# Spreading the shifted image copies over partitions k + 4 i, and reordering the tensor engine's work ahead of the first taps

### Which function is being tuned?

```python
x = x + conv(gn(x), ...)        # gn: group norm over 32 groups of 8 channels
x = x + halo_attention(gn(x), ...)

def conv(v):                                   # v = gn(x)
    f = relu(cw @ v + conv_b)                  # 256 -> 64 channels, 1 x 1
    g = relu(cw @ mean_pixels(v) + conv_b)     # one value per image and channel
    K_img = g[:, :, None] * wk + kernel_b      # 25 taps; the same with wk2 for 9 dilated taps
    Wd = relu(k0 * K_img + k1 * K_img.mean(0) + kb)       # the mean is over all 16 images
    y1 = depthwise_5x5(f, Wd) + adap_bias                 # every image has its own taps
    y2 = depthwise_3x3_dilated(f, W2) + atrous_bias
    return fuse_w @ concat(y1, y2) + fuse_b    # 128 -> 256 channels
```

### Which lines change?

- **Copies.** Copy k of an image goes into partitions k, k + 4, ..., k + 124 instead of 32 k to 32 k + 31; `KROWS` is 128, and rows 3, 7, ... hold zero. The channels of f are permuted on the host (`perm`) so that `write_f(n)` is one DMA of 64 partitions instead of four of 16; the masks and `sel` are laid out to match, and semaphore counts fall from 64 to 16.
- **Zeroing.** POOL zeroes the whole of `fc[0]` and `fc[1]` (128 x 2452) after the scaled weights of batches 0 and 1, in place of the last 4 columns of each at the start. SP waits for it ahead of `copies(0)`.
- **Attention weights.** They and `sx` move out of `fc[1]` into `reg` behind the x slots; they are loaded behind x as before, without a wait.
- **POOL.** The scaled weights of the last batch also wait for that batch's pixel means (`s_gm`).
- **Order on PE.** The attention product moves ahead of the `g` product, the bias products behind it; the second half of `f_pair(5)` between the two spreads; `f_pair(6)` and `f_pair(7)` ahead of the taps of image 0.
- **Order on ACT.** The scaling into `at` moves behind `store_f(4)`; `store_f(5)` and `store_f(6)` stand between the last part of image 0's tap weights and the tap weights of image 1.
- **Order on SP.** `write_f(0)` to `write_f(3)`, both first copies, `write_f(4)` to `write_f(9)`; the later writes come behind `copies(n + 2)` one image later than before.

The diff, without the hunks that only turn a count of 64 into 16 or change a constant's size:

```diff
@@ -77,7 +77,7 @@
 
         xs = sb("xs", [128, N * NC2 * HW])
         fc = [sb(f"fc{b}", [128, COPY]) for b in range(2)]
-        reg = sb("reg", [128, 3072 + WALL])
+        reg = sb("reg", [128, 3072 + WALL + 96])
         yt = reg[:, 0:1024]
         y2 = [reg[:, 1024:2048], reg[:, 2048:3072]]
         wa = sb("wa", [128, WALL])
@@ -99,8 +99,8 @@
         yb, mixv = cst[:, COLS["yb"]], cst[:, COLS["mix"]]
         sel, mask16 = cst[0:64, COLS["sel"]], cst[0:64, COLS["mask16"]]
         wkc, bkc, onc, mask4 = (cst[0:KROWS, COLS[k]] for k in ("wk", "bk", "on", "mask4"))
-        wv, wot = fc[1][:, 0:512], fc[1][:, 512:1024]
-        sx = fc[1][0:64, 1024:1536].rearrange("p (n g v) -> p n g v", n=N, v=2)
+        wv, wot = reg[:, 3672:4184], reg[:, 4184:4696]
+        sx = reg[0:64, 4696:5208].rearrange("p (n g v) -> p n g v", n=N, v=2)
 
         sm = sb("sm", [128, 624])
         cut = [0]
@@ -202,26 +202,22 @@
             for n in range(N):
                 sp.dma_start(xs[:, n * NC2 * HW:(n + 1) * NC2 * HW].rearrange("p (c f) -> p c f", c=NC2),
                              x_v[:, n * NC2:(n + 1) * NC2, :]).then_inc(s_x[n], 16)
-            sp.wait_ge(s_fcz, 2)
             sp.dma_start(wv.rearrange("p (k c) -> p k c", k=2),
                          wkv[C:2 * C, :].rearrange("(k p) c -> p k c", p=128)).then_inc(s_attw, 16)
             sp.dma_start(wot.rearrange("p (k o) -> p k o", k=2),
                          wout_t.rearrange("(k p) o -> p k o", p=128)).then_inc(s_attw, 16)
-
             def write_f(n):
                 sp.wait_ge(s_fev, n // 2 + 1)
                 m = 64 * (n % 2)
-                for c4 in range(4):
-                    sp.dma_start(bass.AP(fd, n * IMG + c4 * SPLIT * SET, [[PLANE, GROUPS], [SET, SPLIT], [1, PLANE]]),
-                                 slots[n // 2][m + c4:m + c4 + 61:4, :].rearrange("p (h f) -> p h f", h=SPLIT)
-                                 ).then_inc(s_fw[n], 16)
+                sp.dma_start(bass.AP(fd, n * IMG, [[PLANE, CM], [CM * PLANE, SPLIT], [1, PLANE]]),
+                             slots[n // 2][m:m + CM, :].rearrange("p (h f) -> p h f", h=SPLIT)).then_inc(s_fw[n], 16)
 
             def copies(n):
-                sp.wait_ge(s_fw[n], 64)
+                sp.wait_ge(s_fw[n], 16)
                 if n >= 2:
                     sp.wait_ge(s_tap, 2 * (n - 2) + 2)
                 for k in range(3):
-                    sp.dma_start(fc[n % 2][32 * k:32 * k + 32, LEAD - k:LEAD - k + RUN],
+                    sp.dma_start(fc[n % 2][k:k + 125:4, LEAD - k:LEAD - k + RUN],
                                  bass.AP(fd, n * IMG, [[SET, 32], [1, RUN]])).then_inc(s_cp[n % 2], 16)
 
             def store_rows(n, r0, r1):
@@ -242,22 +238,19 @@
                 sp.wait_ge(s_inner, n + 1)
                 store_rows(n, IN0, IN1)
 
-            for n in range(6):
+            for n in range(4):
                 write_f(n)
+            sp.wait_ge(s_fcz, 2)
             copies(0)
-            write_f(6)
-            write_f(7)
-            sp.wait_ge(s_smm, 2)
-            sp.wait_ge(s_atm, 1)
             copies(1)
-            write_f(8)
-            write_f(9)
+            for n in range(4, 10):
+                write_f(n)
             for n in range(N):
                 if n + 2 < N:
                     copies(n + 2)
-                if n < 3:
-                    write_f(10 + 2 * n)
-                    write_f(11 + 2 * n)
+                if 1 <= n < 4:
+                    write_f(8 + 2 * n)
+                    write_f(9 + 2 * n)
                 if 6 <= n < 14:
                     whole(n - 6)
                 if n in (12, 13):
@@ -290,8 +283,6 @@
                 pool.wait_ge(s_pool, steps[0])
 
             pool.memset(minus_half, -0.5)
-            for b in range(2):
-                pool.memset(fc[b][:, RUN:COPY], 0.0).then_inc(s_fcz, 1)
             link(pool.memset(epsc, EPS))
             pool.memset(reg[:, 0:3 * FCH], 0.0).then_inc(s_zero, 1)
             pool.memset(own[:, :], 0.0).then_inc(s_zero, 1)
@@ -302,6 +293,8 @@
 
             def scaled_weights(k):
                 pool.wait_ge(s_rstd, k + 1)
+                if k == BATCHES - 1:
+                    pool.wait_ge(s_gm, BATCHES)
                 if k == 0:
                     pool.wait_ge(s_cw, 16)
                 if k >= 2:
@@ -314,6 +307,8 @@
             for k in range(BATCHES):
                 power(k)
                 scaled_weights(k)
+                if k < 2:
+                    pool.memset(fc[k][:, :], 0.0).then_inc(s_fcz, 1)
             pool.wait_ge(s_w0, 2)
 
             def taps(n):
@@ -434,8 +429,9 @@
             def taps(n):
                 act.wait_ge(s_pre, n)
                 if n == 1:
-                    act.wait_ge(s_fw[4], 64)
-                    act.wait_ge(s_fw[5], 64)
+                    act.wait_ge(s_fw[4], 16)
+                    act.wait_ge(s_fw[5], 16)
+                    act.wait_ge(s_smm, 2)
                 if n >= 2:
                     act.wait_ge(s_tap, 2 * (n - 2) + 2)
                 for c4 in range(4):
@@ -485,16 +481,17 @@
             x_sums(2, 2)
             for u in range(4):
                 x_sums(3, u)
-            for q in range(2, 6):
+            for q in range(2, 5):
                 store_f(q)
+            act.wait_ge(s_atm, 1)
+            act.activation(at[:, :], pf[0][:, 0:HALF], ACT.Copy, scale=1.0 / KEYS).then_inc(s_at, 1)
             act.wait_ge(s_p0, 1)
             for c4 in (3,):
                 ins = act.activation(wchannel(0, c4), taps_of(0), ACT.Relu, scale=mask4[:, c4:c4 + 1])
             ins.then_inc(s_w0, 1)
-            act.wait_ge(s_atm, 1)
-            act.activation(at[:, :], pf[0][:, 0:HALF], ACT.Copy, scale=1.0 / KEYS).then_inc(s_at, 1)
+            store_f(5)
+            store_f(6)
             taps(1)
-            store_f(6)
             store_f(7)
             for n in range(1, N):
                 if n + 1 < N:
@@ -775,27 +772,28 @@
             f_pair(4)
             groups(3)
             f_pair(5, (0,))
-            pe.wait_ge(s_gm, BATCHES)
-            for c in range(NC2):
-                mm = pe.matmul(px[:, 64:64 + N], cw[:, c, :], gm[:, c, :], start=(c == 0), stop=(c == NC2 - 1))
-            mm.then_inc(s_gmm, 1)
-            f_pair(5, (1,))
-
-            pe.wait_ge(s_sx, 1)
-            flat = fc[1][0:64, 1024:1536]
-            pe.matmul(px[0:KROWS, 0:64], sel, flat[:, 0:64], start=True, stop=True).then_inc(s_smm, 1)
-            pe.wait_ge(s_sx, 2)
+            pe.wait_ge(s_attw, 32)
             pe.wait_ge(s_fev, 4)
-            pe.matmul(pf[0][0:KROWS, HALF + 64:HW], sel, flat[:, 64:512], start=True, stop=True).then_inc(s_smm, 1)
-            for c in range(NC2):
-                pe.matmul(pt0[:, 96 + c:97 + c], fw[:, 128 * c:128 * (c + 1)], yb, start=True, stop=True)
-            shifts(3)
-            pe.wait_ge(s_attw, 32)
             for c in range(NC2):
                 for e in range(NC2):
                     mm = pe.matmul(pf[0][:, C * c:C * (c + 1)], wv[:, C * e + 128 * c:C * e + 128 * (c + 1)],
                                    wot[:, C * e:C * (e + 1)], start=(e == 0), stop=(e == NC2 - 1))
             mm.then_inc(s_atm, 1)
+            pe.wait_ge(s_gm, BATCHES)
+            for c in range(NC2):
+                mm = pe.matmul(px[:, 64:64 + N], cw[:, c, :], gm[:, c, :], start=(c == 0), stop=(c == NC2 - 1))
+            mm.then_inc(s_gmm, 1)
+            shifts(3)
+            for c in range(NC2):
+                pe.matmul(pt0[:, 96 + c:97 + c], fw[:, 128 * c:128 * (c + 1)], yb, start=True, stop=True)
+            pe.wait_ge(s_sx, 1)
+            flat = reg[0:64, 4696:5208]
+            pe.matmul(px[0:KROWS, 0:64], sel, flat[:, 0:64], start=True, stop=True).then_inc(s_smm, 1)
+            f_pair(5, (1,))
+            pe.wait_ge(s_sx, 2)
+            pe.matmul(pf[0][0:KROWS, HALF + 64:HW], sel, flat[:, 64:512], start=True, stop=True).then_inc(s_smm, 1)
+            f_pair(6)
+            f_pair(7)
 
             def taps(n, h):
                 i = 2 * n + h
@@ -865,10 +863,7 @@
                         group_product(k)
                     if n == when + 1:
                         attention(k)
-                if n == 0:
-                    f_pair(6)
-                    f_pair(7)
-                else:
+                if n >= 1:
                     fuse(n - 1, 0)
                     fuse(n - 1, 1)
             fuse(N - 1, 0)
@@ -890,7 +885,7 @@
     for c4 in range(4):
         for ph in range(4):
             for e in range(6):
-                p = 32 * (e // 2) + 8 * c4 + 2 * ph + e % 2
+                p = 4 * (8 * ph + 4 * (e % 2) + c4) + e // 2
                 mask4[p, c4] = 1.0
                 for r in range(2):
                     for rho in range(4):
@@ -904,11 +899,11 @@
     row = np.arange(128)
     sel = np.zeros((128, KROWS), np.float32)
     mask16 = np.zeros((128, GROUPS), np.float32)
-    for ch in range(CM):
-        mask16[ch, ch // 4] = 1.0
```

(12 more changed lines are left out.)

8 lines of the change are left out of this document (4 added, 4 removed).

### What did one profiled run look like?

The page is one execution under the profiler, slowest core; times in us unless marked ns, Lnnn a source line. Parts: engine busy times, 40 slices in busy tenths (PEclk is TensorE's granted clock), DMA queues, the critical chain, the costliest instruction groups (busy, mean ns, idle before and its releaser), DMA issues.

```text
span 204.0 us, 3894 instructions
## 1 busy us (share of the span) xinstructions
PE 162.2 (80%) x1376; PEld 101.3 (50%) x1376; DVE 151.0 (74%) x342; ACT 126.4 (62%) x241; POOL 89.0 (44%) x139
## 2 busy tenths in 40 slices
PE   0001696966597999999999999999999999999430
PEld 0000322322256375676586676586586587584330
DVE  0198948888492418989989789899789899799930
ACT  2667469989346264775695585695495695444520
POOL 8802305050508304124337557328857417527530
PEclk9999999999999999999999999999999999999955
DMA  6999999999499999999637679996999998972997
GB/s 207 406 410 409 410 408 410 409 395 252 132 192 206 229 212 224 220 223 209 147 77 176 136 258 210 309 289 159 322 291 239 280 339 209 335 276 112 381 358 282
DMA packets 24466, 54.82 MB, mean 269 GB/s; under 512 B 2560, under 2 KB 14592, under 8 KB 22912
## 3 DMA queue, kind: packets, MB, share of 16 engines
q1 hardware_dynamic: 24032, 54.14, 87.5%
q10 hardware_dynamic: 416, 0.44, 0.9%
HBM read 32.78 MB, written 21.79 MB: 268 GB/s over the span
## 4 chain that ended last, share of the span: by engine, by line
PE 64%; SPq 26%; DMA 3%; issue 2%; ACT 1%; DVE 1%; POOL 1%; DVEq 0%; ACTq 0%
PE pt L819 29%; PE pf L831 28%; SPq L203 14%; SPq L215 9%; PE pf L757 3%; DMA fc<-fd 3%; PE px L856 3%; SPq L208 2%; PE px L845 1%; ACT junkt L455 1%; POOL cw L398 1%; SPq L224 0%; SPq L206 0%; DVE xs L182 0%; DVEq L66 0%
## 5 line engine op out<-in xcount | busy, mean ns | idle before, releaser
L458 ACT ACTIVATE junkt<-xs,sm 128x1024 bf16<-128x1024 f32 x31 | 35.6, 1149 | 37.7 <-DVE xs L672 37.7
L831 PE MATMUL pf<-reg,cst 128*128 128x512 f32 x128 | 58.8, 603 | 0.0
L672 DVE SCALAR_TENSOR_TENSOR xs<-pf,cst,xs 128x1024 f32<-128x1024 f32 x31 | 39.5, 1273 | 7.0 <-PE pf L831 7.0
L418 ACT ACTIVATE wa<-xs 128x1024 bf16<-128x1024 f32 x28 | 29.3, 1053 | 10.3 <-DMA xs<-x_dram 10.3
L654 DVE STREAM_TRANSPOSE reg<-pt 128x512 f32<-128x512 f32 x32 | 23.0, 717 | 17.1 <-PE pt L819 14.1
L831 PEld LDWEIGHTS pf<-reg,cst 128*128 128x128 f32 x128 | 23.0, 190 | 24.9 <-issue 24.4
L329 POOL TENSOR_TENSOR pre<-cst,sv 96x512 f32<-96x512 f32 x15 | 15.8, 1056 | 43.7 <-ACT wa L442 19.6
L819 PEld LDWEIGHTS pt<-fc,wa 96*64 96x64 f32 x512 | 27.8, 136 | 7.1 <-issue 5.3
L819 PE MATMUL pt<-fc,wa 96*64 96x128 f32 x512 | 29.8, 274 | 1.4 <-DMA fc<-fd 1.4
L819 PEld LDWEIGHTS pt<-fc,reg 96*64 96x64 f32 x512 | 27.9, 136 | 5.9 <-issue 5.9
L819 PE MATMUL pt<-fc,reg 96*64 96x128 f32 x512 | 29.7, 273 | 0.0
(11 more groups left out here) (102 smaller groups left out, 130.8 us busy)
## 6 DMA issues: line engine op xcount, KB each, us to landing
xs<-x_dram SPq DMA_DIRECT2D x16, 1024.0 KB, 18.6
fc<-fd SPq DMA_DIRECT2D x48, 306.0 KB, 5.3
out_dram<-xs SPq DMA_DIRECT2D x10, 1024.0 KB, 6.1
out_dram<-xs SPq DMA_DIRECT2D x12, 256.0 KB, 4.6
out_dram<-xs SPq DMA_DIRECT2D x6, 512.0 KB, 3.6
fd<-own SPq DMA_DIRECT2D x40, 76.5 KB, 5.6
fd<-reg SPq DMA_DIRECT2D x24, 76.5 KB, 4.6
cst<-columns_dram ACTq DMA_DIRECT2D x1, 304.0 KB, 4.3
```

Of the source, the lines that this page charges most:

```text
L418: act.activation(junkl[m % 2], plane(n, c), func, scale=scale, accum_out=dst).then_inc(s_xs, 1)
L458: act.activation(junk[m % 2], plane(n, c), ACT.Square, bias=nwb[:, c:c + 1], accum_out=accq[:, 1, m:m + 1]).then_inc(s_sq, 1)
L672: dve.scalar_tensor_tensor(out=plane(n, c), in0=pf[c][:, :], scalar=fb[:, c:c + 1], in1=plane(n, c), op0=ALU.add, op1=ALU.add, accum_out=r ...
L831: mm = pe.matmul(pf[c][:, h * HALF:(h + 1) * HALF], fw[:, 128 * c:128 * (c + 1)], y2[n % 2][:, h * HALF:(h + 1) * HALF], start=True, stop= ...
```

### How long did it take before?

| | us |
|---|---|
| median of the three runs shown | 208.08 |
| the profiled execution | 205.92 |
| its span, from the first to the last instruction | 204.0 |
| PE busy | 162.2 (80% of the span) |
| DVE busy | 151.0 (74%) |
| ACT busy | 126.4 (62%) |
| POOL busy | 89.0 (44%) |

### What did the forecast say?

PE's own work was taken to bound the kernel after 62.75 us; closing two waits (3.43) less a new hole (0.95) gives 2.48, by the chain 2.70: 205.92 - 2.70 = 203.2 us, range 202.3 to 206.0.

### Faster or slower?

New time over old: 0.984, so faster.

The changed kernel takes 205.01 us at the median of 20 runs (202.68 to 207.36), the kernel before 207.15 us in the 20 runs beside it. The ratio is 0.984, with a 95% interval of 0.981 to 0.987; disturbed runs are left out of it, nine of the changed kernel's 20 among them (206.0 to 207.4 us), so it isn't the quotient of the two medians, which is 0.990. That is a gain of 1.6%, within the 2% that count as no change. The forecast was 203.2 against a profiled execution of 205.92, a ratio of 0.987. The profiled execution of the changed kernel took 203.09 us, 2.83 less than that of before; 2.70 were forecast.

The account below looks back on a forecast made before the run.

Parts of the forecast that it names:

- new hole ahead of it: PE idle between the bias products' end at 55.99 and the first spread at 56.94: 0.95 us.
- Both holes: PE's old waits, 2.07 us for `gm` ahead of the `g` product and 1.36 us for copies ahead of the taps, go.
- The bound of 203.6: Forecast's upper bound, if the first spread L786 comes no earlier than before: gain 2.7 - 0.32 us.
- The memset: POOL's zeroing after batch 1, 2.11 us, beside DVE's L565: taken as nothing; rival that it holds DVE, 205.3 us, 8 in 100.
- The 128 rows: 128 rows instead of 96 in TensorE's weight loads and POOL's multiply: taken to cost nothing.
- The copies of image 2, the thin place: Copies between image 0's taps and image 2's taps have 7.28 us; no hole was taken.
- the rival's hole of 0.3 to 1.4 us: Image 2's copies come late, being no faster than before: 203.5 to 204.6 us, 8 in 100.
- ACT had the image-1 weights ready as forecast (68.0): ACT, after pair 6's evacuations, finishes image 1's weights at 68.0, needed at 70.5.
- The last `gm` step: POOL's last-batch multiply waits for `gm`, so DVE's L565 isn't held and `gm` comes about 0.87 us earlier.
- Issuing a write of 512 pieces: SP's issue of one write, near 1.1 us by slope; 3.3 if in proportion to the pieces.
- The landing: Image 2's copies: median landing 5.4 us plus issues of 2.23 make 7.6; a hole of 0.3 us if no faster.
- The rival "no gain": PE's wait moves instead of going, if ACT's evacuations and weights come 5.2 us late: 205.9 us, 10 in 100.

Follow-up runs that it names:

- m1: Changed kernel with a POOL addition that reads two operands in place of the memset behind batch 1; executed once, span 202.7 us against 201.2.
- u1: Changed kernel with each copy put back into 32 neighbouring partitions (96 rows); median 203.66 us, ratio 0.9793 to the kernel before.
- u3: Changed kernel with pairs 6 and 7 put back behind the taps of image 0; median 207.21 us, ratio 1.0018 to the kernel before.
- a2: Kernel before with only the attention product moved behind the first half of pair 5; median 209.09 us, ratio 1.0099.
- b7: Changed kernel with 12 extra matmuls in PE's waits, pair 5's second half ahead of the first spread, pair 2 evacuated earlier; median 200.57 us, ratio 0.9681.
- a1: Kernel before with only pairs 6 and 7 moved ahead of the taps of image 0; median 206.62 us, ratio 0.9939.
- a3: Kernel before with both PE edits (pairs 6 and 7 ahead, attention product early), nothing of the DMA part; median 205.22 us, ratio 0.9864.
- w2: Kernel before with 12 extra, unused matmuls in PE's waits; median 208.08 us, ratio 1.0021.
- b5: Changed kernel with 12 extra matmuls, POOL's `gm` wait in every batch, pair 5's second half ahead of the first spread; median 202.13 us, ratio 0.9730.
- w1: Changed kernel with 12 extra, unused matmuls in PE's waits; median 202.21 us, ratio 0.9786 to the kernel before.

### Why was the prediction right?

By its own steps, in us of the profiled execution:

| step | predicted | after |
|---|---|---|
| pair 5's first half begins | 50.84 | 51.14 |
| attention product | 52.56 | 53.00 |
| `g` product | 54.53 | 54.84 |
| first spread | 56.94 | 56.92 |
| new hole ahead of it | 0.95 | 0.69 |
| second half of pair 5 | 57.26 | 57.29 |
| second spread | 58.98 | 59.15 |
| pairs 6 and 7 | 59.90 | 60.10 |
| first taps | 66.77 | 67.02 |
| first fuse | 74.14 | 74.12 |

**The mechanism was right.** Both holes closed in the way the prediction said, and one smaller hole opened ahead of the first spread. On the same timeline the first fuse comes 2.65 us earlier (76.77 to 74.12), against 2.70.

**That the steps agree to some hundredths is luck.** The first spread starts within 0.02 us of its forecast because two misses cancel. The sum took the front as unchanged, and it came 0.3 us later. And the sum let the spread move with DVE's work. But the spread of before has no wait in the earlier trace rows: it stood behind pair 5's second half, while DVE's scales were ready earlier. The timelines of DVE, of before and then of the changed kernel:

```profile
56.77 0.75 DVE L621 TENSOR_TENSOR fc<-cst,sm 64x64 f32<-64x64 f32 x2
```

```profile
56.65 0.75 DVE L618 TENSOR_TENSOR reg<-cst,sm 64x64 f32<-64x64 f32 x2
```

The changed kernel's spread, which does wait, starts 0.27 us behind the start of this row, at 56.92. With the same distance the spread of before could have started at 57.04 instead of 57.26, so the prediction put the new hole 0.22 us too long (an estimate from these rows). The rest is 0.11 us by which DVE's first instruction followed the `g` product sooner (0.55 us, 0.66 forecast). Behind the spread, half a pair took 1.86 us instead of 1.72 and the taps of both images 7.10 instead of 7.37, which cancel in part too. The bound of 203.6 is 203.5 by its own terms (205.92 - 2.38); nothing hangs on it.

**What had been put at nothing was nothing.** The memset (2.14 us, 2.11 forecast) left DVE at 0.16 us, and m1 supports the reason given. The 128 rows cost no time in the taps: 3.67 us, against 3.72. The copies of image 2, the thin place, landed in time, as they do even at the old landing of 5.4 us (u1): the rival's hole of 0.3 to 1.4 us took three issues at 2.23 us, and in u1 the issues of copies up to there took 0.42 us each at the median. ACT had the image-1 weights ready as forecast (68.0):

```profile
65.24 2.71 ACT L438 ACTIVATE reg<-pre,cst 128x512 f32<-128x512 f32 x4
```

**The last `gm` step held too.** DVE's instruction of the last batch fell from 1.03 us to 0.16, POOL's multiply moving behind it; where the wait isn't there, in batch 2, the two still meet (timelines of DVE and POOL of the changed kernel):

```profile
53.85 0.16 DVE L562 TENSOR_TENSOR sm<-sm 128x8 f32<-128x8 f32 x1
...
54.35 1.05 POOL L303 TENSOR_TENSOR junkt<-cw,sm 128x512 f32<-128x512 f32 x1 [0.61 <-POOL sm L292]
...
43.91 1.05 POOL L303 TENSOR_TENSOR junkt<-cw,sm 128x512 f32<-128x512 f32 x1
...
43.93 1.05 DVE L559 TENSOR_TENSOR sm<-sm 128x8 f32<-128x8 f32 x1 [0.39 <-POOL sm L292]
```

**Terms that were mis-sized.** Issuing a write of 512 pieces was put at 1.1 us from a slope between two rows; it took 0.71 (1.42 for two; 0.80 at the median of the eight writes behind these), where one of 128 pieces had taken 0.82, so the number of pieces costs next to nothing here. The landing was left at 5.4 for the bound; it is 3.9. Both only added to cover that was there already, so neither moved the sum.

**What the sum lacked: the clock behind a pause.** The prediction counted a wait as its own length. In u3 a wait of 1.46 us cost another 1.7 in the taps behind it, in a2 one of 4.94 us cost another 3.1. The rival "no gain" named ACT's evacuation and weights as what could eat the gain; ACT's part in u3 is 0.82 us, and the clock takes twice that. It may also bear on the 1.8 us by which the median lies above 203.2. Runs of the changed kernel with a mean granted clock of 0.976 to 0.977 took 202.7 to 203.2 us, at 0.969 it was 203.0 to 204.1, at 0.961 to 0.962 204.0 to 204.3, at 0.959 to 0.960 205.7 to 206.2, and at 0.953 206.7 to 207.4. Of before, three executions at 0.977 took 205.5 to 205.9, those at 0.969 207.0 to 209.2. At 0.977 the two differ by 2.3 to 3.2 us, the forecast's 2.70 within; at 0.969 by 2.9 to 6.2. The two profiled executions are at 0.977 and 0.969, so the closeness of 2.83 to 2.70 is in part chance. That the clock is the cause of this spread is only argued: a trace exists of one execution each, and b7 stays within 0.6 us while its mean clock goes from 0.960 to 0.976, so it matters where PE is slow and whether something waits for it.

**Which part of the change does it.** The pairs' place carries the gain (a1 wins 0.6% alone, u3 loses all without it). The attention product alone loses (a2), and beside the pairs it wins nothing while the copies come late: the middle is 25.31 in a3 and 25.14 in a1. What the change does on SP, one DMA per write and the new order together, is worth 2.0 us of the middle once both are there (a3). The partitions k + 4 i are worth nothing that was measured (u1). The parts don't add up: each makes room that another must fill.

### What carries over to other kernels?

Filling a hole on the engine that bounds the kernel pays only if the next thing that it waits for comes earlier too; follow each edit to the next wait, and try the parts alone, since one of them may lose what the whole wins. Price a wait of PE with the slower matmuls that may follow it, not by its length alone, and where PE must wait, give it work from later, as the pairs here. Where one engine's instruction falls beside another's, look at what the neighbour reads before holding its duration against the change. And compare a stretch over several executions before crediting an edit with it: what one pair of traces showed for the extra matmuls came back in w2, but not in b5 to b7.

### What did the runs show of the hardware?

- **Half the clock behind pauses of very different length.** The granted clock was 0.50 behind waits of 4.94 us (a2) and 0.70 us (u1) and 0.54 to 0.61 behind 1.46 us (u3), yet the 2.07 us of before were followed by half a pair in 1.94 us, as at full speed. Behind nearly the same hole, 0.69 us in the changed kernel and 0.70 in u1, the same matmuls took 1.94 and 3.08 us. The length of the one wait doesn't decide it; what does, these runs don't settle.
- **The record of the clock can miss it.** At the start of the changed kernel's pairs the windows show 1.00, while the matmuls take nearly twice what the same ones take later; in u1, in the stretch with a granted clock of 0.50, matmuls of this shape took up to 1057 ns (line L754: count, ns min/median/max, first and last start):

```profile
L754 PE MATMUL pf<-xs,junkt x10: 1061/1061/1116, 23.1 to 26.5; 128*64 128x512 f32 x10
L754 PE MATMUL pf<-xs,junkt x32: 592/592/643, 60.1 to 66.6; 128*64 128x512 f32 x32
```

```profile
23.00:26.00 3.00, 3.00 (x9) 1.04 (x11) 2.87 (x7) 2.64 (x5) 1.09 (x1) 1.00 1.02 408
```

- **Extra matmuls in PE's pauses went with a shorter front**: 48.75 to 49.29 us in the three executions that have them without the `gm` wait in every batch (w1, w2, b7), against 49.55 to 50.81 in seven without them (before, after, a1, a2, a3, u1, u3). How they do it is not settled, since the first pairs ran fast in only two of the three.
